# Reordered heads of five stages and a residual's store moved by one batch, in a two-layer macaron network on one core

## What was changed

In a1, VectorE waits for GpSimd's fills ahead of the first copy of values and not ahead of the first statistics. In c1 and in s3, each batch's mixed inputs are made in the order keys first, receptance second, and keys wait for two of the four; c1's first batch is mixed ahead of the second batch's norm. In s1, the second norm's factor is one power of var * (1 + 1e-6) + 1e-5 * 1e-6 in place of two powers and three products; the residual's store stands one batch later in SyncE's order. In s2, ScalarE fills the first 2 instead of the first 4 states' diagonals and VectorE the rest, eight blocks an instruction. In s3, `omu` is computed after the first skips.

```diff
@@ qkv, vector
-                dve.wait_ge(fills_ready, 3)
...
+                    if b == 0:
+                        dve.wait_ge(fills_ready, 3)
                     for c in range(LT // 2):
@@ channel_mix
-        USES = [(b, "t", k) for b in range(2) for k in range(4)]
+        USES = [(0, "t", k) for k in range(4)]
         for b_ in range(B):
-            for kind, b in (("k", b_), ("t", b_ + 2), ("r", b_), ("v", b_)):
+            for kind, b in (("k", b_), ("t", b_ + 2), ("r", b_), ("v", b_)) if b_ else (("k", 0), ("t", 1), ("r", 0), ("t", 2), ("v", 0)):
...
-                    m, h = k // 2, k % 2
+                    m, h = 1 - k // 2, k % 2
...
                 stat(0)
                 gathered(0)
-                stat(1)
+                dve.wait_ge(mu_loaded, 16)
+                dve.tensor_scalar(omu[:, :, :], mus[:, :, :], -1.0, 1.0, ALU.mult, ALU.add).then_inc(omu_ready, 1)
                 for t in range(LT):
                     normed(0, t)
+                stat(1)
                 gathered(1)
+                mixed(0)
                 for t in range(LT):
                     normed(1, t)
                 stat(2)
                 gathered(2)
-                mixed(0)
...
                 def keys(dst, b, c):
-                    pe.wait_ge(mix_ready, 4 * b + 4)
+                    pe.wait_ge(mix_ready, 4 * b + 2)
@@ mamba_inputs, sync
                         sp.wait_ge(zs_ready, IT_ * b + j + 1)
                         sp.dma_start(zsd[b][j * P:(j + 1) * P, :], zs[j][:, :]).then_inc(zs_stored[j], 16)
+                    if 1 <= b < B - 1:
+                        residual(b + 1)
                     sp.wait_ge(uc_ready, IT_ * (b + 1))
...
                         sp.dma_start(bcd[b][:, c:c + BANK], xd[lo:lo + 2 * NS, c:c + BANK]).then_inc(xd_stored, 16)
-                    if b + 2 < B:
-                        residual(b + 2)
@@ mamba_inputs, gpsimd
+                    pool.tensor_scalar(veps2[:, :], v, 1.0 + EPS2, EPS * EPS2, ALU.mult, ALU.add).then_inc(p_step, 1)
+                    pool.wait_ge(p_step, 2 * b + 1)
+                    pool.tensor_tensor(r12[b % 2][:, :], veps2[:, :], neg_half[:, :], ALU.pow).then_inc(r12_ready, 1)
                     pool.tensor_scalar(veps[:, :], v, EPS, None, ALU.add).then_inc(p_step, 1)
...
+                    pool.tensor_tensor(r1[:, :], veps[:, :], neg_half[:, :], ALU.pow).then_inc(r1_ready, 1)
...
@@ mamba_inputs, vector
                 def normed(b):
-                    dve.wait_ge(scales_ready, 3 * (b + 1))
+                    dve.wait_ge(r12_ready, b + 1)
@@ mamba_scan
+                act.wait_ge(turned, 2)
+                act.copy(duT[0][:, :, :].rearrange("p c d -> p (c d)"), psB[1][:, :]).then_inc(turn_copied, 1)
                 act.wait_ge(turn_copied, 1)
                 for n, c in MADE_FIRST:
-                    if n < NB:
+                    if n < BY_ACT:
                         block_(n, c, 0)
...
+                rest = [(n, [c for m, c in MADE_FIRST if m == n]) for n in range(BY_ACT, NS)]
+                rest = [(n, len(cs)) for n, cs in rest if cs]
+                for n, m in rest:
+                    dve.tensor_tensor(diag[:, n, 0:m, :], ident[:, :].rearrange("p (o d) -> p o d", o=1).to_broadcast([P, m, P]),
+                                      bt[0][:, 0:m, n:n + 1].to_broadcast([P, m, P]), ALU.mult).then_inc(diag_begun, 1)
+                dve.wait_ge(diag_begun, len(rest))
@@ mamba_mix, vector
-                dve.wait_ge(mu_loaded, 16)
-                dve.tensor_scalar(omu[:, :, :], mus[:, :, :], -1.0, 1.0, ALU.mult, ALU.add).then_inc(omu_ready, 1)
                 dve.wait_ge(dv_loaded, 16)
...
                 skips(0)
+                dve.wait_ge(mu_loaded, 16)
+                dve.tensor_scalar(omu[:, :, :], mus[:, :, :], -1.0, 1.0, ALU.mult, ALU.add).then_inc(omu_ready, 1)
```

More of the change, by code:

```diff
@@ L1601, in _ @@
                     shifted(0, k)
-                turned(1)
-                for k in range(4):
-                    shifted(1, k)
                 for b in range(B):
@@ L1613, in _ @@
                     squared(b, 3)
-                    if b + 2 < B:
+                    if b == 0:
+                        turned(1)
+                        for k in range(4):
+                            shifted(1, k)
+                    elif b + 2 < B:
                         turned(b + 2)
@@ L1620, in _ @@
                         act.activation(sg[:, c, :], bank(b, "r", c)[:, :], ACT.Sigmoid).then_inc(sg_ready, 1)
-                        if b + 2 < B:
+                        if b and b + 2 < B:
                             shifted(b + 2, c)
+                    if b == 0:
+                        turned(2)
+                        for k in range(4):
+                            shifted(2, k)
             @block.vector
             def _(dve):
-                dve.wait_ge(mu_loaded, 16)
-                dve.tensor_scalar(omu[:, :, :], mus[:, :, :], -1.0, 1.0, ALU.mult, ALU.add).then_inc(omu_ready, 1)
                 def stat(b):
@@ L1732, in _ @@
                     elif kind == "r":
+                        if k == 0:
+                            pe.wait_ge(mix_ready, 4 * b + 4)
                         by_row(dst, mix[b % 2][:, 0], wr, k, r_ready)
@@ L1779, in mamba_inputs @@
         mv = [a.sb(f"mv{u}", [P, LT, 2]) for u in range(2)]
-        veps, vr, vrr, veps2, r2 = (a.sb(n, [P, LT]) for n in ("veps", "vr", "vrr", "veps2", "r2"))
+        veps, veps2 = a.sb("veps", [P, LT]), a.sb("veps2", [P, LT])
         r1 = a.sb("r1", [P, LT])
@@ L1794, in mamba_inputs @@
         bn_ready, stats_ready, p_step, scales_ready = (a.sem(n) for n in ("bn_ready", "stats_ready", "p_step", "scales_ready"))
-        r2_ready = a.sem("r2_ready")
+        r12_ready, r1_ready = a.sem("r12_ready"), a.sem("r1_ready")
         xm_ready, xr_ready = a.sem("xm_ready"), a.sem("xr_ready")
@@ L1903, in scales @@
                 def scales(b):
-                    m, v, n = mv[b % 2][:, :, 0], mv[b % 2][:, :, 1], 5 * b
+                    m, v = mv[b % 2][:, :, 0], mv[b % 2][:, :, 1]
                     pool.wait_ge(stats_ready, b + 1)
@@ L1910, in scales @@
                     if b:
-                        pool.wait_ge(scales_ready, 3 * b)
+                        pool.wait_ge(r12_ready, b)
+                        pool.wait_ge(scales_ready, 2 * b)
+                    pool.tensor_scalar(veps2[:, :], v, 1.0 + EPS2, EPS * EPS2, ALU.mult, ALU.add).then_inc(p_step, 1)
+                    pool.wait_ge(p_step, 2 * b + 1)
+                    pool.tensor_tensor(r12[b % 2][:, :], veps2[:, :], neg_half[:, :], ALU.pow).then_inc(r12_ready, 1)
                     pool.tensor_scalar(veps[:, :], v, EPS, None, ALU.add).then_inc(p_step, 1)
[L1913 to L1916, removed]
+                    pool.wait_ge(p_step, 2 * b + 2)
+                    pool.tensor_tensor(r1[:, :], veps[:, :], neg_half[:, :], ALU.pow).then_inc(r1_ready, 1)
+                    pool.wait_ge(r1_ready, b + 1)
                     pool.tensor_scalar(one_r[b % 2][:, :], r1[:, :], 1.0, None, ALU.add).then_inc(scales_ready, 1)
-                    pool.wait_ge(p_step, n + 3)
-                    pool.tensor_tensor(vrr[:, :], vr[:, :], r1[:, :], ALU.mult).then_inc(p_step, 1)
                     pool.tensor_tensor(mr[b % 2][:, :], m, r1[:, :], ALU.mult).then_inc(scales_ready, 1)
[L1921 to L1926, removed]
                 scales(0)
@@ L2039, in gathered @@
                     if b >= 2:
-                        dve.wait_ge(scales_ready, 3 * (b - 1))
+                        dve.wait_ge(scales_ready, 2 * (b - 1))
                         dve.wait_ge(xm_ready, b - 1)
@@ L2056, in residual @@
                 def residual(b):
+                    dve.wait_ge(scales_ready, 2 * (b + 1))
                     if b:
@@ L2230, in mamba_scan @@
         BLOCKS = [[(n, c) for n in range(NS) for c in range(NC) if due(n, c) == k] for k in range(2 * UPB)]
+        BY_ACT = 2
         MADE_FIRST = [(n, c) for n in range(NS) for c in range(NC) if due(n, c) < UPB]
@@ L2362, in _ @@
                 act.copy(bt[0][:, :, :].rearrange("p c n -> p (c n)"), psB[0][:, 0:NC * NS]).then_inc(turn_copied, 1)
+                act.wait_ge(turned, 2)
+                act.copy(duT[0][:, :, :].rearrange("p c d -> p (c d)"), psB[1][:, :]).then_inc(turn_copied, 1)
                 act.wait_ge(turn_copied, 1)
                 for n, c in MADE_FIRST:
-                    if n < NB:
+                    if n < BY_ACT:
                         block_(n, c, 0)
[L2367 to L2370, removed]
+                act.wait_ge(diag_ready, BY_ACT)
+                act.wait_ge(diag_begun, NB - BY_ACT)
+                act.sem_inc(diag_ready, sum(n >= BY_ACT and c == NC - 1 for n, c in MADE_FIRST))
                 sequences(act, step)
@@ L2457, in _ @@
                 dve.wait_ge(consts_loaded, 48)
-                for n, c in MADE_FIRST:
-                    if n >= NB:
```

(5 more changed lines are left out.)

## The program it belongs to

```python
x = x + 0.5 * _L0_ffn_ref(_layernorm(x), ...)        # experts, stages m1
x = x + _L0_attn_ref(_layernorm(x), ...)             # stages a1 (qkv), a2
x = x + 0.5 * _L0_ffn_ref(_layernorm(x), ...)        # stages m2
x = x + 0.5 * _L1_ffn_ref(_layernorm(x), ...)        # channel mix, stage c1
x = x + _L1_attn_ref(_layernorm(x), ...)             # state space model, stages s1, s2, s3
x = x + 0.5 * _L1_ffn_ref(_layernorm(x), ...)        # channel mix, inside s3

# channel mix
xr = mu_r * x + (1.0 - mu_r) * x_prev
xk = mu_k * x + (1.0 - mu_k) * x_prev
r = sigmoid(xr @ W_r.T); k_act = square(relu(xk @ W_k.T)); out = r * (k_act @ W_v.T)

# state space model, on an input that is normalised already; it normalises again (EPS = 1e-06)
h = (x - mu) / sqrt(var + EPS) * ln_gamma + ln_beta
u, z = split(h @ in_proj_w.T)
uc = silu(causal_conv4(u) + conv_b)
dt, Bm, Cm = split(uc @ x_proj_w.T); delta = softplus(dt @ dt_proj_w.T + dt_proj_b)
state = exp(delta * A) * state + delta * Bm * uc; y = sum_n(state * Cm)    # over 1024 tokens
out = ((y + uc * D) * silu(z)) @ out_proj_w.T + x
```

## The kernel as it stood

| | us |
|---|---|
| median of 3 runs (4733.12 to 4746.62) | 4733.85 |
| the profiled execution's own time | 4738.97 |
| its span | 4737.2 |
| PE busy | 4081.9 (86%) |
| VectorE busy | 3092.8 (65%) |
| GpSimd busy | 2379.9 (50%) |
| ScalarE busy | 2332.1 (49%) |

### Profiler output for the unedited kernel

One profiled execution on the slowest core, in us unless ns is written; L12 is line 12 of the kernel. 1 busy time (PEld: TensorE's weight loads), 2 busy tenths in 40 slices (PEclk: granted clock), 3 DMA queues, 4 the chain that ended last, 5 costly groups with the idle time before them and its releaser, 6 DMA issues. The chain is left out here.

```text
span 4737.2 us, 119303 instructions
## 1 busy us (share of the span) xinstructions
PE 4081.9 (86%) x49836; PEld 2639.8 (56%) x49836; DVE 3092.8 (65%) x5297; ACT 2332.1 (49%) x3872; POOL 2379.9 (50%) x1558
## 2 busy tenths in 40 slices
PE   6399788899999998389969767799999999997698
PEld 6266554233333327356657333378788878876576
DVE  5411154888888867611155566589899899997575
ACT  1022133577777771111234455677767776774233
POOL 1134444222222224034422234489999999998464
PEclk6599998899999998599989888899999999999899
DMA  6133366656566527143331444744334343332662
GB/s 221 60 74 51 65 223 212 91 92 96 95 95 96 98 62 247 31 115 51 45 95 56 149 170 181 263 105 102 98 90 100 98 102 84 101 101 81 240 231 71
DMA packets 339597, 549.39 MB, mean 116 GB/s; under 512 B 55488, under 2 KB 239200, under 8 KB 339040
## 3 DMA queue, kind: packets, MB, share of 16 engines
q1 hardware_dynamic: 285552, 467.46, 37.5%
q0 software_dynamic: 24576, 34.10, 4.5%
q10 hardware_dynamic: 28912, 40.02, 2.4%
HBM read 327.30 MB, written 212.32 MB: 114 GB/s over the span
## 5 line engine op out<-in xcount | busy, mean ns | idle before, releaser
L2489 POOL TENSOR_TENSOR s_hc<-s_hs,s_ct 128x1024 f32<-128x1024 f32 x512 | 1214.2, 2386 | 71.7 <-DVE s_hs L2468 57.1
L2468 DVE TENSOR_TENSOR_SCAN s_hs<-s_dA,s_psB 128x1024 f32<-128x1024 f32 x512 | 1168.2, 2286 | 105.2 <-PE s_psB L2395 32.3
L2395 PE MATMUL s_psB<-s_diag,s_duT 128*32 128x128 f32 x32768 | 974.1, 275 | 74.3 <-DVE s_hs L2468 41.8
L2395 PEld LDWEIGHTS s_psB<-s_diag,s_duT 128*32 128x32 f32 x32768 | 919.0, 111 | 177.7 <-issue 92.2
L1351 DVE CUSTOM_DVE_ANT_0 a_masked<-a_psM,k_later 128x1024 f32<-128x1024 f32 (+7 forms) x1024 | 724.8, 750 | 145.3 <-PE a_psM L1409 142.5
L1333 ACT ACTIVATE a_wt<-a_psE 128x512 f32<-128x512 f32 (+1 forms) x1216 | 625.2, 579 | 268.0 <-PE a_psE L1435 258.2
L2339 ACT ACTIVATE s_dA<-s_dlt,s_aneg 128x1024 f32<-128x1024 f32 x512 | 587.5, 1147 | 342.2 <-DVE s_hs L2468 338.6
L1312 POOL TENSOR_SCALAR_AFFINE_SELECT a_wt<-a_wt 128x512 f32<-128x512 f32 x256 | 163.2, 637 | 692.0 <-ACT a_wt L1333 691.9
L2319 ACT ACTIVATE s_diag<-s_ident,s_bt 128x128 f32<-128x128 f32 x972 | 322.1, 387 | 13.4 <-ACT s_ys L2328 13.4
L1409 PE MATMUL a_psM<-a_kst,a_qst 96*128 96x512 bf16 (+3 forms) x1152 | 305.7, 330 | 14.6 <-DVE a_mx L1351 10.8
L1435 PE MATMUL a_psE<-a_qst,a_kst 99*128 99x512 bf16 (+3 forms) x1152 | 308.6, 329 | 6.6 <-ACT a_wt L1333 6.4
(11 more groups left out here) (361 smaller groups left out, 6500.7 us busy)
## 6 DMA issues: line engine op xcount, KB each, us to landing
s_dlt<-dd SPq DMA_DIRECT2D x128, 512.0 KB
a_qst<-qs SPq DMA_DIRECT2D x144, 128.0 KB
a_kst<-ks SPq DMA_DIRECT2D x144, 128.0 KB
yd<-s_ys ACTq DMA_DIRECT2D x33, 512.0 KB
vs<-a_va ACTq DMA_DIRECT2D x32, 512.0 KB, 3.7
zsd<-s_zs SPq DMA_DIRECT2D x32, 512.0 KB, 8.7
ucd<-s_uc SPq DMA_DIRECT2D x8, 2048.0 KB, 14.2
dd<-s_dl SPq DMA_DIRECT2D x32, 512.0 KB, 9.2
```

The lines of the kernel that those rows point to most:

```text
L2395: ins = pe.matmul(psB[s][DG * m:DG * (m + 1), c * P:(c + 1) * P], duT[j % 2][:, c, DG * r:DG * (r + 1)], diag[:, place(NB * g + m, u), c, ...
L2468: dve.tensor_tensor_scan(hs[k % 2][:, :], dA[k % 2][:, :], psB[s][:, :], 0.0, ALU.mult, ALU.add).then_inc(scanned, 1)
L2489: pool.tensor_tensor(hc[NB * (g % 2) + r][:, :], hs[k % 2][:, :], ct[:, g, :], ALU.mult).then_inc(weighed, 1)
```

## Measured

Change in run time: -2.4%.

The changed kernel takes 4629.83 us (median of 4 runs, 4613.16 to 4632.99) against 4737.16 us for the kernel before beside it (4 runs): a ratio of 0.9763, 95% interval 0.9735 to 0.9792. The profiled execution's span is 4627.6 us, 109.6 us shorter.

What follows compares the result with a forecast made beforehand. The prediction took s1's late residual store, which holds back product stores and so the norm's scales, as the large cost. Its terms, 82 + 6 + 6 + 9 = 103 us saved, gave 4630 us, range 4608 to 4665.

Steps and rivals of the forecast that it cites:

- four stretched batches of s1: In s1, storing the residual one batch later brings four batches from 60.9 back to 40.4 us: 4 x 20.5 = 82 us.
- The chain behind it: In s1, the late residual store delays product stores; GpSimd idles 35.98 us, scales come late, the norm takes 17.07 us.
- what the one power is worth: In s1's head, one power less on GpSimd takes about 3.3 us off a 5.48 us wait, twice: 6 us.
- The last stage (s3): The changes in the last stage, s3, give 5 us, by estimate.
- The diagonals of s2: In s2, the changed filling of the diagonals gives 3 us, by estimate.
- The first channel mix: In c1, first keys start some 8 us earlier, the second batch's transposes cost PE 2 us again: 6 us.
- Starting the first norm of a1 at once: In a1, starting the first norm at once gives 1 us, by estimate.
- The fear that did not cost: GpSimd's freed products collide with residual and convolutions in every batch, wider diagonals run slowly: about 4760 us; slower, chance 0.02.

## Afterwards

### Why the prediction was right, and where it was not

**Main cause.** In stage s1, VectorE's norm of eight instructions ran at the same time as GpSimd's sums and products in four of eight batches, and took 15.06 to 17.19 us instead of 2.67. The four in the timeline of the kernel before:

```profile
2731.86 17.06 DVE L2052 TENSOR_SCALAR s_xm<-s_xt,s_mv,s_r 128x256 f32<-128x256 f32 x8 [7.26 <-POOL s_r L1926]
...
2792.19 17.07 DVE L2052 TENSOR_SCALAR s_xm<-s_xt,s_mv,s_r 128x256 f32<-128x256 f32 x8 [6.68 <-POOL s_r L1926]
...
2852.89 17.19 DVE L2052 TENSOR_SCALAR s_xm<-s_xt,s_mv,s_r 128x256 f32<-128x256 f32 x8 [6.50 <-POOL s_r L1926]
...
2913.95 15.06 DVE L2052 TENSOR_SCALAR s_xm<-s_xt,s_mv,s_r 128x256 f32<-128x256 f32 x8 [6.43 <-POOL s_r L1926]
```

That made these batches 58.5 to 61.1 us long; the others took 39.6 to 40.4. The change makes the norm's scales ready in time, both by the earlier stores of GpSimd's products and by one power in place of a longer chain. None of the eight norms overlaps any more and the stage is 85.8 us shorter, of the whole kernel's 107 us by the medians. With GpSimd merely told to wait for the norm, and nothing of the change made, the kernel already fell from 4739.48 to 4674.16 us.

**The time.** 4630 us were predicted, 4608 to 4665 as the range, and 4629.83 measured. That the two agree to under 1 us is luck: the terms below missed by up to 5 us, some up and some down, some 5 us came from between a1 and m2 without a shown cause, and the four runs of the changed kernel lie between 4613.16 and 4632.99. The forecast that four stretched batches of s1 fall back to 40.4 us held: 4 x 20.5 = 82 us were forecast, and the lengths of batches in the two traces add up to 79.8, one of the four having taken 58.5 us and not 60.9. The chain behind it also held. The residual's store held back the product stores, GpSimd's fourth product of a batch waited for one of three buffers, the scales came after it, and the norm fell among GpSimd's next products. With a fourth buffer alone, the stores as late as ever, the kernel took 4656.57 us; with the store moved alone 4657.24 us.

**The step that fell short: what the one power is worth.** The norm's factor from one power instead of two was put at 6 us, for the stage's head alone, and all 82 us were put down to the moved store, as two terms that add. The head's part was right: the first `uc` products start 47.6 us into the stage and not 53.6. But with the one power alone, the store left late, the kernel took 4660.58 us, 79 us less than the 4739.48 beside it. The factor then comes some 3.3 us sooner, and the norm just ends before GpSimd's next sum (0.97 us before it in one batch). By stage lengths the store alone is worth 80.1 us, the power alone 81.9 and both 85.8. Either ends the overlap, and the second adds only what the first leaves: the head's 6 us, or the late start of the norm. The sum came out right only because 6 us is just what the power adds when the store is moved as well.

**The terms off in size.**

- The last stage (s3) gave 9.9 us, not 5. By the two timelines its first transposes start about 1.2 us sooner. In the second and third batches some 2.8 us more come off (from one batch's reciprocal roots to the next's, 44.3 instead of 46.8 us and 44.8 instead of 45.2). The last batch, which the prediction overlooked, gave 5.9: there nothing else hides that keys wait for four mixed parts, and now they wait for two. The timelines of the last batch, before and then after:

```profile
4699.29 1.28 DVE L2726 SCALAR_TENSOR_TENSOR s_mix<-s_xT,s_mus,s_before 128x1024 f32<-128x1024 f32 x1 [3.03 <-ACT s_before L2648]
...
4705.10 1.68 DVE L2726 SCALAR_TENSOR_TENSOR s_mix<-s_xT,s_mus,s_before 128x1024 f32<-128x1024 f32 x1
...
4706.93 8.62 PE L2786 MATMUL s_ps<-s_mix,s_wk 128*128 128x512 f32 x16 [4.57 <-DVE s_mix L2726]
```

```profile
4595.63 1.28 DVE L2737 SCALAR_TENSOR_TENSOR s_mix<-s_xT,s_mus,s_before 128x1024 f32<-128x1024 f32 x1 [3.03 <-ACT s_before L2659]
...
4598.85 7.11 PE L2799 MATMUL s_ps<-s_mix,s_wk 128*128 128x512 f32 x16 [0.16 <-DVE s_mix L2737]
```

  From the first mixed part to the keys it is 3.2 us and no longer 7.6. PE, idle for 0.16 us and not 4.57, also takes 7.11 us for them instead of 8.62.

- The diagonals of s2, filled in wider instructions, gave nothing, not 3 us. VectorE's nine wide instructions took 9.77 us, and the first scan began 17.9 us into the stage instead of 21.3. By the fifth scan only 1.1 us of that was left (33.2 against 34.3 us into the stage), and the stage ended at the same length. What took the rest was not tried.

- The first channel mix gave 7.4 us, not 6. Its first keys start 9.4 us sooner, and 2 go back to the second batch's transposes, as was forecast.

- Starting the first norm of a1 at once gave 1.5 us, not 1: the transposes of qkv begin 13.9 us after the first fill and not 15.5. The other 5 us between a1 and m2 are not shown to come from the change, since kernels with a1 untouched had 234.2 to 241.2 us from that fill to attention's first load, and the changed one 233.1.

**The fear that did not cost.** The prediction's way to a slower kernel was that the freed products would collide with residual and convolutions. The residual does collide: over the stage it takes 31.8 us instead of 21.7. It stands where VectorE waits for ScalarE anyway. The convolutions, which read one input from PSUM, run alongside GpSimd's products at 1.27 us each, as alone. DMA carried 253 GB/s over the middle batches instead of 175, and PE was busy for 200.13 of 202 us there, so it held nothing up.

### What to carry to other kernels

When a VectorE row is several times its usual length, look at what GpSimd does in the same microseconds before blaming the row's own input: here a wait that merely kept the two apart was worth 65 us of 4739. Where a late start leads into such an overlap, a few microseconds anywhere in the chain that makes it late can be worth the whole overlap, so the chain's parts must not be priced as independent terms: ask what each alone would do. And look at a pipeline's last batch as at its first, since both are exposed to waits that the steady batches hide.

### What the runs showed of the hardware

The length of the overlap was unexpected. In s1 the two engines did not share evenly: GpSimd's instructions kept their length and VectorE's gave way. The timeline of the kernel before, inside the stretched norm:

```profile
2792.37 2.43 POOL L1835 TENSOR_TENSOR s_dl<-s_pos,s_dl 128x1024 f32<-128x1024 f32 x1 [0.22 <-ACT s_dl L1990]
2794.89 2.35 POOL L1839 TENSOR_TENSOR s_du<-s_dl,s_uc 128x1024 f32<-128x1024 f32 x1
2797.19 2.40 POOL L1835 TENSOR_TENSOR s_dl<-s_pos,s_dl 128x1024 f32<-128x1024 f32 x1
```

GpSimd's instructions stay at 2.34 to 2.43 us, and a pair of them starts every 4.8 us there as elsewhere. VectorE's norm tiles, 0.41 us at the median of the stage, have a median of 2.44 us in this norm. Seven of GpSimd's instructions run from 2792.37 to 2809.10, and the eight tiles end at 2809.26: about one tile gets in per GpSimd instruction.

The Trainium skill, page "SBUF — State Buffer", section "Who interferes with whom", says that VectorE and GpSimd share one pair of ports, that whoever issues first holds it for the whole instruction while the other fully blocks, and that `tensor_scalar` can enter the modes that use it. The trace agrees for VectorE, with 17.07 us for eight tiles beside seven instructions of 2.4 us; that GpSimd is blocked in its turn does not show in s1, where its instructions are no longer and no further apart. The section also says that a VectorE instruction with at most one input in SBUF, outside those modes, does not contend; the convolutions, with one tensor from PSUM and one from SBUF, bear it out at 1.27 us with and without GpSimd at work.

In the head of s3 both engines lose, and the changed kernel still has that overlap: four VectorE instructions of two SBUF tensors (L2697, 128x1024) take 9.07 us from 4317.72, where one alone takes 1.28, and four products of GpSimd beside them 12.17 us, where one alone takes 2.34. It costs PE nothing there: PE has other work until 4331.37 us and starts on those products at 4331.47.

TensorE's granted clock over the middle batches of s1 was 0.85 of full speed before, a mean over stretches at either of its two levels, where PE stood idle for 15.29 to 18.12 us in each batch. It was 1.00, the upper level throughout, after, where PE was busy for 200.13 of 202 us.
